# Second layer's projections: k's two halves made per 128 channels, and the row statistics and aggregates moved on VectorE

## What was changed

The high and the low half of k are made for 128 channels at a time, each tied to TensorE's product of those channels; the first edge row is followed by k's high halves, and the other three edge rows come behind them. On VectorE the order of six steps becomes: k's low halves, `layernorm` of chunk n + 2, low half of `xn`, `aggregate`, `mix`, low half of `x_k` (before: `layernorm`, k's low half, `aggregate`, low half of `xn`, `mix`, low half of `x_k`).

```diff
--- before.py
+++ after.py
@@ -1111,7 +1111,7 @@
                                  qc[:, s].rearrange("p h m t -> p (h m) t")).then_inc(stored[s], 16)
                     sp.wait_ge(kr_low, n + 1 + 1)
                     sp.dma_start(d["kr"][b, :, :, t].rearrange("h p t -> p h t"), kr[:, s]).then_inc(stored[s], 16)
-                    sp.wait_ge(kc_low, n + 1)
+                    sp.wait_ge(kc_low, KT * n + KT)
                     sp.dma_start(d["kc"][b, :, :, t].rearrange("h (m p) t -> p (h m) t", p=P),
                                  kc[:, s].rearrange("p h m t -> p (h m) t")).then_inc(stored[s], 16)
                     sp.wait_ge(qr_low, n + 1)
@@ -1244,8 +1244,8 @@
                         for k in range(KT):
                             nc.scalar.activation(prev[:, i, k, 1:CH + 1], ps_t[:, k, :], ACT.Copy,
                                                  scale=mix_prev[:, i, k:k + 1]).then_inc(prev_done, 1)
-                        if i and between:
-                            between()
+                            if i and k == 0 and between:
+                                between()
 
                 def xk_high_of(n, first=False):
                     act.wait_ge(mix_done, 2 * KT * n + KT)
@@ -1293,8 +1293,9 @@
                     nc.scalar.activation(qc[:, s, 0], ps_c[:], ACT.Copy, scale=q_factor).then_inc(qc_high, 1)
 
                     def keys_high():
-                        act.wait_ge(kc_mm, n + 1)
-                        nc.scalar.activation(kc[:, s, 0], ps_c[:], ACT.Copy, scale=k_factor).then_inc(kc_high, 1)
+                        for m in range(KT):
+                            act.wait_ge(kc_mm, KT * n + m + 1)
+                            nc.scalar.activation(kc[:, s, 0, m], ps_c[:, m], ACT.Copy, scale=k_factor).then_inc(kc_high, 1)
 
                     if left >= 1:
                         xn_of(n + 1, c + 1, keys_high)
@@ -1436,16 +1437,18 @@
                         dve.wait_ge(qr_mm, 2 * n + i + 1)
                         nc.vector.scalar_tensor_tensor(t_q[:], ps_a[:, i, :], factor[:, WQ:WQ + 1], table[:, t],
                                                        ALU.mult, ALU.mult).then_inc(qr_parts, 1)
+                    for m in range(KT):
+                        dve.wait_ge(kc_high, KT * n + m + 1)
+                        nc.vector.scalar_tensor_tensor(kc[:, s, 1, m], ps_c[:, m], factor[:, WUK:WUK + 1], kc[:, s, 0, m],
+                                                       ALU.mult, ALU.subtract).then_inc(kc_low, 1)
                     if left >= 2:
                         layernorm(n + 2, c + 2, b + (c + 2) // XS)
-                    dve.wait_ge(kc_high, n + 1)
-                    nc.vector.scalar_tensor_tensor(kc[:, s, 1], ps_c[:], factor[:, WUK:WUK + 1], kc[:, s, 0],
-                                                   ALU.mult, ALU.subtract).then_inc(kc_low, 1)
+                    if left >= 1:
+                        xn_low_of(n + 1)
                     if left >= 2:
                         dve.wait_ge(stats_done, TPC * (n + 2) + TPC)
                         aggregate(n + 2)
                     if left >= 1:
-                        xn_low_of(n + 1)
                         mix(n + 1, c + 1)
                         xk_low_of(n + 1)
                     dve.wait_ge(qr_high, n + 1)
@@ -1528,8 +1531,7 @@
                         if j == TPC // 2:
                             pe.wait_ge(qc_low, n + 1)
                             for m in range(KT):
-                                mm = products(ps_c[:, m, :], [(lambda h: w_uk[:, h, m * P:(m + 1) * P], lambda h: lat[:, 1])], both)
-                            mm.then_inc(kc_mm, 1)
+                                products(ps_c[:, m, :], [(lambda h: w_uk[:, h, m * P:(m + 1) * P], lambda h: lat[:, 1])], both).then_inc(kc_mm, 1)
                         mm = tokens(ps_r[:, j, :], xr_half, w_r, j)
                     mm.then_inc(r_mm, 1)
 
@@ -1538,7 +1540,7 @@
                         mm = products(ps_val[:, j, :], [(lambda h: lat[:, 1, j * P:(j + 1) * P], lambda h: w_uv[:, h])], ((0, 0), (0, 1)))
                     mm.then_inc(val_mm, 1)
 
-                    pe.wait_ge(kc_low, n + 1)
+                    pe.wait_ge(kc_low, KT * n + KT)
                     pe.wait_ge(act_done, n + 1)
                     pe.wait_ge(late_loaded, 48)
                     for j in range(TPC):
```

## What the kernel has to compute

```python
xn = layernorm(x)                        # 4 x 2048 x 256
c_q = xn @ W_DQ                          # 256 -> 64
Qc, Qr = c_q @ W_UQ, rope(c_q @ W_QR)    # 64 -> 256, 64 -> 128
c_kv = xn @ W_DKV                        # 256 -> 64
Kc, Kr = c_kv @ W_UK, rope(xn @ W_KR)    # 64 -> 256 ("k" of the change), 256 -> 8
V = c_kv @ W_UV
prev = concatenate([zeros, xn[:, :-1]], axis=1)
xr = mu_r * xn + (1 - mu_r) * prev
xk = mu_k * xn + (1 - mu_k) * prev
gate = silu(sigmoid(xr @ W_r.T) * (square(relu(xk @ W_k.T)) @ W_v.T))
# then causal attention over Q, K, V with 16 heads, @ W_O, and x = x + s * gate
```

## The kernel as it stood

| what | value |
|---|---|
| time, median of 3 runs | 2026.55 (2025.97 to 2027.44) |
| the profiled execution's own time | 2026.82 |
| its span | 2025.1 |
| busy share of the span: PE, DVE, ACT, POOL | 94%, 85%, 85%, 27% |
| one chunk of the second layer's projections (first edge row to first edge row, timeline) | 17.8 |
| PE, DVE, ACT, POOL busy within 757.5 to 775.3, one chunk | 17.41, 15.06, 14.82, 12.24 |

### One profiled run, no edit

The page is one execution under the profiler, slowest core; times in us unless marked ns, Lnnn a source line. Parts: engine busy times, 40 slices in busy tenths (PEclk is TensorE's granted clock), DMA queues, the critical chain, the costliest instruction groups (busy, mean ns, idle before and its releaser), DMA issues. The chain is left out here.

```text
span 2025.1 us, 53401 instructions
## 1 busy us (share of the span) xinstructions
PE 1900.1 (94%) x22950; PEld 978.9 (48%) x22950; DVE 1729.8 (85%) x2249; ACT 1727.0 (85%) x2153; POOL 547.4 (27%) x426
## 2 busy tenths in 40 slices
PE   3999999999995999998999999999999999999986
PEld 1565565655653566664444443444434444344445
DVE  5999999999987788886888888888888888888878
ACT  5767867777666888886999999999999999999972
POOL 0564554655644666764000000000000000000004
PEclk9999999999997999998999999999999999999999
DMA  3001001001112356567221222222222222122129
GB/s 108 22 22 42 22 22 42 22 22 42 54 42 78 129 191 204 190 170 210 70 75 55 67 68 74 73 55 68 68 74 72 62 62 55 51 62 60 56 96 329
DMA packets 130220, 166.24 MB, mean 82 GB/s; under 512 B 13632, under 2 KB 101696, under 8 KB 129728
## 3 DMA queue, kind: packets, MB, share of 16 engines
q1 hardware_dynamic: 127952, 160.59, 26.5%
q10 hardware_dynamic: 2032, 2.24, 0.3%
HBM read 91.21 MB, written 71.57 MB: 80 GB/s over the span
## 5 line engine op out<-in xcount | busy, mean ns | idle before, releaser
L1757 ACT ACTIVATE c_probs<-c_ps_b 128x1536 f32<-128x1536 f32 x544 | 891.9, 1640 | 0.0
L1871 PE MATMUL c_ps_o<-c_probs,c_v 128*32 128x256 f32 (+3 forms) x6656 | 582.3, 453 | 3.9 <-DVE c_probs L1789 0.8
L1789 DVE TENSOR_SCALAR c_probs<-c_probs 128x2048 f32<-128x2048 f32 (+2 forms) x415 | 433.7, 1055 | 68.2 <-ACT c_probs L1757 67.8
L1851 PE MATMUL c_ps_b<-c_qk 24*128 24x256 f16 (+2 forms) x8064 | 459.9, 294 | 5.7 <-PEq L1094 5.7
L1851 PE MATMUL c_ps_a<-c_qk 24*128 24x256 f16 (+2 forms) x2688 | 449.9, 294 | 6.5 <-ACT c_probs L1756 4.9
L1756 ACT ACTIVATE c_probs<-c_ps_a 128x512 f32<-128x512 f32 x544 | 422.9, 777 | 2.5 <-PE c_ps_a L1851 2.4
L1851 PEld LDWEIGHTS c_ps_b<-c_qk 24*128 24x128 f16 x8064 | 222.8, 93 | 332.6 <-ACT c_probs L1757 243.9
L2022 POOL TENSOR_TENSOR d_prod<-d_prod,d_x 128x1024 f32<-128x1024 f32 x4 | 13.1, 3262 | 1029.4 <-DVE d_prod L2011 1029.4
L1871 PEld LDWEIGHTS c_ps_o<-c_probs,c_v 128*32 128x32 f32 x6656 | 161.7, 109 | 245.8 <-issue 126.9
L278 POOL TENSOR_TENSOR a_hidh<-a_hid,a_hidh 128x512 f16<-128x512 f32 x128 | 207.2, 1648 | 135.2 <-ACT a_hidh L404 134.0
L1794 DVE TENSOR_SCALAR c_probs<-c_probs 128x1536 f32<-128x1536 f32 (+2 forms) x208 | 165.6, 803 | 55.9 <-ACT c_probs L1757 53.6
(11 more groups left out here) (272 smaller groups left out, 2776.9 us busy)
## 6 DMA issues: line engine op xcount, KB each, us to landing
v_d<-b_val SPq DMA_DIRECT2D x16, 1024.0 KB
c_v<-v_d SPq DMA_DIRECT2D x64, 256.0 KB
rows<-in_x SPq DMA_DIRECT2D x16, 512.0 KB, 4.9
x_d<-rows_out SPq DMA_DIRECT2D x16, 512.0 KB, 3.3
rows<-x_d SPq DMA_DIRECT2D x16, 512.0 KB, 5.0
qc_d<-b_qc SPq DMA_DIRECT2D x16, 512.0 KB
kc_d<-b_kc SPq DMA_DIRECT2D x16, 512.0 KB
gate_d<-rows_out SPq DMA_DIRECT2D x16, 512.0 KB, 3.3
```

Of the source, the lines that this page charges most:

```text
L1757: nc.scalar.activation(probs[:, t % NPROB, PARTS[1]], ps_b[:, t % 2], ACT.Exp, scale=unscale).then_inc(exp_b_done, 1)
L1789: nc.vector.tensor_scalar(tile, tile, P_MAX, P_MIN, ALU.min, ALU.max).then_inc(clip_done, 1)
L1851: mm = nc.tensor.matmul(into, k[rows, hk, kt * P:(kt + 1) * P], tokens[rows, hq], start=(i == 0), stop=(i == len(TERMS) - 1), tile_positio ...
L1871: mm = nc.tensor.matmul(ps_o[j * VW:(j + 1) * VW, column:column + w], v[:, kt, j * VW:(j + 1) * VW], probs[:, step % NPROB, j, at:at + w], ...
```

## Timing with the edit

New time over old: 0.9968, so close to no change.

| | before | after |
|---|---|---|
| median of 7 runs | 2026.55 (2025.89 to 2027.44) | 2020.18 (2019.41 to 2020.72) |
| ratio after / before, 95% interval | | 0.9968 (0.9957 to 0.9980) |
| span of the profiled execution | 2025.1 | 2017.9 |
| mean granted clock | 0.985 | 0.985 |

The kernel is 6.4 us faster by the medians; the two profiled executions, 2026.82 and 2019.70, lie 7.1 apart, so sums of the trace come out a little larger. The change acts once in each chunk, so one chunk is read first. Here is the timeline of the kernel after, in the columns of the earlier trace rows: the same steps, from one chunk's transposes to the next chunk's.

A forecast was written before the change was run, and what follows sets the result against it. The prediction took TensorE as the limit, with only its 0.39 us wait per chunk to remove; after VectorE's delay 0.27 stays, and 15 times 0.27 is 4.1 us, 2026.55 to 2022.5, range 2019.8 to 2026.9.

The forecast's parts named there:

- a case that had been given a chance of 0.46: Whole kernel: faster by over 0.2%, chance 0.46; within 0.2% had 0.47, slower by over 0.2% had 0.07.
- TensorE is the limit: Second layer's chunks: TensorE busy 261.2 of 267.0 us, idle nearly all at the gate's last product behind k's low half.
- this wait, 0.39 us a chunk, is all that the change can take away: Gate's last product behind k's low half: 0.39 us in each of 15 chunks goes, the most to be gained.
- k's high halves right behind the first edge row: ScalarE and VectorE: first high half ends near 760.9, the two low halves near 762.3, not at 763.17.
- VectorE pays 0.45: VectorE idles about 0.45 us ahead of k, 0.12 before; x_k's low half ends about 0.45 later, near 768.85.
- the slack ahead of x_k's product is used up: x_k's product: TensorE wants the low half at 768.77; slack of 0.77 goes, 0.27 to 0.3 of 0.39 stays.
- the aggregates only change places: VectorE's run up to x_k's low half: the aggregates move within it, and nothing else leaves it.
- The sum: Second layer's 15 chunks: 15 times 0.27 is 4.1 us, from 2026.55 to 2022.5.

## Looking back

### Why the prediction was right in its direction and short in its size

The forecast was 2022.5 us, in a range of 2019.8 to 2026.9; measured were 2020.18, with 2026.55 before. That is 0.3% faster, a case that had been given a chance of 0.46, next to 0.47 for a change within 0.2%, on whose edge the forecast lay. The main cause of the gain: TensorE's wait for k's low half, ahead of the last product of the gate, is gone, which frees 0.65 us in each of 15 chunks, and 0.20 of it is given back at a new wait, that of the product of x_k for its low half. One table of six kernels shows it, in us from a chunk's transposes, each from one profiled chunk. In each kernel the other chunks, from the second to the fourteenth, have the same length within 0.01.

| kernel | k's low half ends | gate's last product loads | product of xn starts | x_k's low half ends | product of x_k starts | chunk | 15 chunks, against before | measured, against before |
|---|---|---|---|---|---|---|---|---|
| before | 5.78 | 5.84 | 9.40 | 11.00 | 11.99 | 17.82 | | |
| after | 4.91 | 5.18 | 8.75 | 11.44 | 11.54 | 17.37 | -6.8 | -6.4 |
| halves, old order on VectorE | 5.68 | 5.73 | 9.29 | 10.90 | 11.88 | 17.71 | -1.7 | -2.6 |
| new order, k whole | 5.65 | 5.70 | 9.26 | 12.17 | 12.27 | 18.10 | +4.2 | +3.9 |
| one statistic ahead of k | 4.92 | 5.18 | 8.75 | 11.11 | 11.34 | 17.17 | -9.8 | -9.1 |
| aggregates ahead of xn | 4.91 | 5.18 | 8.74 | 11.57 | 11.67 | 17.50 | -4.8 | -4.6 |

The chunk less the start of x_k's product is 5.83 in all six, so what comes before it decides the time. The product of x_k starts 2.59 behind that of xn where x_k's low half is early enough (before, halves in the old order, one statistic ahead) and 2.79, 2.93 and 3.01 behind it where TensorE waits for that half.

Point by point:

- The step that TensorE is the limit, and that its one wait is that behind k's low half: right. With that wait gone and no new one of size (one statistic ahead of k) the time fell furthest.
- The step that this wait, 0.39 us a chunk, is all that the change can take away: it failed. That bound was 5.8 us in 15 chunks, and 6.4 were gained. The wait was worth 0.65: so much earlier does the product of xn start in the kernel after, and with one statistic moved ahead of k, which leaves no new wait, a chunk takes 17.17 instead of 17.82. The 0.39 is the idle time between matmul records whose ends are modelled. The row of matmuls ahead of the wait spans 1.04, and the gate's product starts 1.43 behind its start before and 0.88 after: a row that nobody holds starts 0.16 before the record ahead of it ends, and this overlap is lost behind a wait too, which makes 0.55. The other 0.10 is in the gate's product itself: the next product starts 3.56 behind it before and 3.46 after. The weight loads showed nearly the whole, 0.67, for the same wait. The Trainium skill (Perfetto Trace Analysis, "Tensor Engine Instruction (MATMUL, LD_WEIGHTS)") says of these records that the profiler estimates a matmul's end and does not observe it. The Trainium skill also says (TensorE: Matmul & The Clock Gate, "Step-by-step: what each phase is for") that the drain of one matmul overlaps the fill of the next. This case's rows agree with both as far as they reach: the product of x_k started 2.59 us after that of xn, whose records span 2.75; what the overlap is made of they don't show.
- The step that k's high halves right behind the first edge row (ScalarE's `prev`), and two low halves, bring the end of k's low half from 763.17 to near 762.3: right. It ended 4.91 behind the transposes, which is 762.30 on the clock of the kernel before.
- The step that VectorE pays 0.45, by idling for the first high half and by two operations for one: right, it idles 0.44 there and x_k's low half ends 0.44 later.
- The step that the slack ahead of x_k's product is used up and some 0.1 is given back: the place was right, the size was short. The start of TensorE's loads was compared with the end of x_k's low half, 0.77 of slack. But TensorE had gained 0.66 there, not 0.39, so 0.66 + 0.44 are 0.33 more than 0.77 allows, and with the 0.07 from the low half to the loads the gap was 0.4. Loads of an unhindered row run about 0.2 ahead of their matmuls (769.16 and 769.38 before); behind the gap they were 0.03 ahead (766.51 and 766.54 after), so this lead absorbed half of it. 0.20 was given back.
- The step that the aggregates only change places, at no cost: right between these two kernels, as in neither they stand directly behind the statistics that they read. But their place matters. Ahead of xn's low half in the changed kernel they would stand there, and with them so it took 2022.19, 2.0 us more.
- The sum: 15 times 0.27 was forecast, 15 times 0.45 is what the trace shows. The two short terms, the wait (0.39 for 0.65) and what is given back (0.12 for 0.20), were both read too small, and partly cancelled. That the time lies in the stated range owes something to luck: had only the wait been misread, 15 times 0.53 would have come off 2026.55, and 2018.6 lies below the range's lower end of 2019.8.

So the halves and the new order need each other. Beside a time of 2026.75 for the kernel before, other kernels show it. With the halves alone, VectorE's steps in their old order, the kernel took 2024.17. With the new order and k in one piece it took 2030.60, slower than before: VectorE idled 1.30 us instead of 0.44 for k's high half.

### What to carry to other kernels

Where TensorE waits, read the wait from the weight loads, and afterwards from the distance between starts of rows of matmuls on either side, not from the gap between matmul records: here the loads said 0.67 and the starts 0.65, the gap 0.39. A step pulled ahead on an in-order engine turns into idle time if its operand is not there yet, so look for a piece of the displaced work that fits the idle time; one of the four statistics did, and was worth another 2.5 us (2017.64 against 2020.18, with 15 times 0.20 in the trace). When an operand gets later, compare it with the time at which its user will want it after the change.

### What the runs showed of the hardware that was not expected

- The busy share of matmuls hides room. Between 669 and 900, all of it in the changed chunks, TensorE was "busy" for 230.39 of 231.00 us in the changed kernel, and a chunk could still be made 0.20 us (1.2%) shorter, by putting one statistic ahead of k's low halves; the same stretch then says 230.91. The changed kernel, then the one with one statistic ahead:

```profile
669.00:900.00 231.00, 230.39 (x1316) 144.73 (x1315) 202.13 (x334) 197.25 (x296) 164.04 (x147) 1.00 0.58 191
```

```profile
669.00:900.00 231.00, 230.91 (x1324) 147.41 (x1322) 204.97 (x343) 199.80 (x298) 165.84 (x151) 1.00 0.60 192
```

- On VectorE a step that waits for the semaphore of the step directly ahead of it started 0.03 us behind its end; one without such a wait started about 0.09 ahead of it. The difference of about 0.12, in each of 15 chunks, accounts for the 2 us that the aggregates' place was worth; what makes it was not separated.
- In every kernel the loads for the 40-column product of the rotary k, and those for the product behind it, start after a gap of 0.42 us each, put down to no other engine. It was the same in all six; its cause was not looked for.
